# Reordering Pool's work, the prologue and the slot of an attention kernel

**Profiler page.** One profiled execution on the slowest core, in us unless ns is written; L12 is line 12 of the kernel. 1 busy time (PEld: TensorE's weight loads), 2 busy tenths in 40 slices (PEclk: granted clock), 3 DMA queues, 4 the chain that ended last, 5 costly groups with the idle time before them and its releaser, 6 DMA issues.

```text
span 556.2 us, 12795 instructions
## 1 busy us (share of the span) xinstructions
PE 477.9 (86%) x4656; PEld 244.9 (44%) x4656; DVE 439.1 (79%) x1123; ACT 390.2 (70%) x731; POOL 211.6 (38%) x435
## 2 busy tenths in 40 slices
PE   2984667795999799799979997997999999999566
PEld 1442223352555355445535543554455554443422
DVE  5878584884899699779959995997799899867573
ACT  1863332684899699689959995996899777888043
POOL 5910139774424453333335334433333450120030
PEclk9998556577999899889979997999899999999758
DMA  4007898689949587695959595776859540000011
GB/s 120 1 1 218 246 354 290 205 264 314 285 132 312 169 279 234 193 272 169 312 172 335 155 283 186 244 236 191 276 160 324 175 156 4 4 2 1 0 38 39
DMA packets 82281, 102.18 MB, mean 184 GB/s; under 512 B 4890, under 2 KB 78330, under 8 KB 82218
## 3 DMA queue, kind: packets, MB, share of 16 engines
q1 hardware_dynamic: 81426, 100.86, 58.0%
q10 hardware_dynamic: 792, 0.50, 0.4%
HBM read 61.52 MB, written 39.44 MB: 182 GB/s over the span
## 4 chain that ended last, share of the span: by engine, by line
PE 54%; DMA 15%; DVE 13%; POOL 7%; ACT 5%; issue 4%; SPq 1%; DVEq 0%; ACTq 0%; POOLq 0%
PE ps L1331 15%; DMA bias<-qe_dram 11%; PE ps L1308 9%; PE ps L1317 9%; PE ps L1291 7%; PE ps L1201 4%; DVE far_max L1074 2%; DVE score_copy L1071 2%; POOL bias L668 2%; ACT probs L857 2%; PE ps L1272 2%; DMA qe_dram<-qe_stage 2%; DMA k<-k_rows 2%; POOL bias L664 1%; DVE bias L984 1%
## 5 line engine op out<-in xcount | busy, mean ns | idle before, releaser
L857 ACT ACTIVATE probs<-ps 128x512 f32<-128x512 f32 x512 | 279.2, 614 | 65.5 <-PE ps L1317 64.8
L1074 DVE TENSOR_REDUCE far_max<-ps 128x1 f32<-128x512 f32 x256 | 174.4, 687 | 35.2 <-PE ps L1291 33.7
L1291 PE MATMUL ps<-k,q 48*128 48x512 bf16 (+3 forms) x704 | 192.4, 348 | 10.0 <-DVE far_max L1074 5.3
L1308 PEld LDWEIGHTS ps<-ident,bias 64*128 64x128 f32 x1408 | 127.6, 143 | 121.1 <-ACT probs L857 93.4
L1071 DVE CUSTOM_DVE_ANT_0 score_copy<-ps,bias 128x512 bf16<-128x512 f32 x256 | 166.1, 685 | 14.7 <-PE ps L1291 10.1
L1317 PE MATMUL ps<-q,k 51*128 51x128 bf16 (+3 forms) x896 | 177.1, 296 | 0.0
L1308 PE MATMUL ps<-ident,bias 64*128 64x64 f32 x1408 | 163.2, 237 | 6.6 <-ACT qe_stage L850 5.6
L1331 PE MATMUL ps<-probs,v_all 128*32 128x512 f32 x1024 | 142.0, 628 | 1.8 <-ACT probs L857 1.6
L664 POOL TENSOR_SCALAR_AFFINE_SELECT bias<-bias 128x384 f32<-128x384 f32 (+1 forms) x64 | 37.1, 580 | 172.7 <-DMA bias<-qe_dram 172.7
L850 ACT COPY qe_stage<-ps 128x512 f32<-128x512 f32 x128 | 73.8, 584 | 38.6 <-PE ps L1272 31.6
L1317 PEld LDWEIGHTS ps<-q,k 51*128 51x128 bf16 x896 | 73.8, 102 | 0.0
(11 more groups left out here) (102 smaller groups left out, 363.1 us busy)
## 6 DMA issues: line engine op xcount, KB each, us to landing
bias<-qe_dram SPq DMA_DIRECT2D x64, 768.0 KB, 7.0
qe_dram<-qe_stage SPq DMA_DIRECT2D x64, 512.0 KB, 8.7
q<-q_rows SPq DMA_DIRECT2D x32, 192.0 KB, 5.6
k<-k_rows SPq DMA_DIRECT2D x32, 102.0 KB
bias<-in_x SPq DMA_DIRECT2D x2, 512.0 KB, 6.0
out<-bias SPq DMA_DIRECT2D x4, 256.0 KB, 2.5
q_rows<-bias SPq DMA_DIRECT2D x1, 768.0 KB, 3.6
q_rows<-late_rows SPq DMA_DIRECT2D x1, 768.0 KB, 8.5
```

Of the source, the lines that this page charges most:

```text
L857: act.activation(probs[:, 4 * (n % 2) + t, :], ps[:, from_bank, :], ACT.Exp).then_inc(t_freed, 1)
L1074: dve.tensor_reduce(far_max[:, par, tile:tile + 1], ps[:, from_bank, :], AX_X, ALU.max).then_inc(s_freed, 1)
L1291: yield pe.matmul(out, q_set[rows, s, h, P * qt:P * qt + P], keys, start=True, stop=True)
L1308: yield pe.matmul(out_all[:, h, 64 * i:64 * i + 64], bias[rows, s, h, qt, w:w + P], ident[rows, 64 * g:64 * g + 64], is_transpose=True, st ...
```

**Old kernel.**

| | before |
|---|---|
| time, median of 3 runs | 556.95 us (556.83 to 557.96) |
| profiled execution, its time / its span | 558.27 us / 556.2 us |
| PE busy | 477.9 us (86%) |
| VectorE (DVE) busy | 439.1 us (79%) |
| ScalarE (ACT) busy | 390.2 us (70%) |
| Pool busy | 211.6 us (38%) |
| mean granted clock of TensorE | 0.891 |
| DMA | 102.18 MB, 184 GB/s over the span |

**Task.**

```python
def attn(x):                        # B=2, T=1024, H=16 heads, G=4 groups of keys, hd=8
    q, k, v = heads(x @ Wq.T), repeat(x @ Wk.T), repeat(x @ Wv.T)
    q = q * hd ** -0.5
    scores = einsum('bhqd,bhkd->bhqk', q, k)
    dist = clip(pos[None, :] - pos[:, None], -127, 127) + 127
    bias = einsum('bhqd,kqd->bhqk', q, E[dist])
    return einsum('bhqk,bhkd->bhqd', softmax(scores + bias), v) @ Wo.T

def ffn(x):                         # M=64 channels of INNER=16 hidden units
    s = x @ Win + bin_
    h = relu(s[..., None] * W1 + b1)
    return (einsum('btmh,mh->btm', h, W2) + b2) @ Wout + bout

x = x + 0.5 * ffn(layernorm(x))
x = x + attn(layernorm(x))
x = x + 0.5 * ffn(layernorm(x))
```

**Modification.** Pool makes the parts of the maxima of unit v + 1 before it fixes the last two bias quarters of unit v + 2, and its prologue has another order. PE turns the maxima at the start of slot 6 of a unit in place of the end of slot 5 (for the last unit it stays), weighs values at the end of a slot in place of ahead of its last tile, and turns outputs one slot later. The first score tile of a slot is interleaved with a `qe` product, the next two with the first two exponent tiles, the last with the last one. In the prologue, keys of the first group are loaded by two transfers in place of four, stores of `qe` go ahead of loads of queries, two stores of unit 3 stand between the stores of the second batch's parts, and the second batch's steps have other slots.

```diff
+def turned_in(n):
+    if n == SLOTS + 1:
+        return UNITS - 1
+    return n // QT - 1 if n % QT == 2 and QT < n < SLOTS else None
+def parted_in(n, t):
+    if t == 3 and n + 3 == SLOTS - QT:
+        return UNITS - 1
+    return (n + 2) // QT if t == 0 and (n + 2) % QT == 0 and 0 <= n + 2 < SLOTS - QT else None
...
 # DMA queue, prologue
-            load_k(0, 0)
-            load_k(0, 1)
-            load_q(2)
+            for base in (0, HB):
+                sp.dma_start(k_set[base:base + KM, 0, :, :], k_rows[0, :, :, 0, :]).then_inc(k_loaded[0], 16)
...
-            load_q(3)
             for quarter in range(4):
                 store_qe(1, quarter)
+            load_q(2)
+            load_q(3)
...
             for i in range(3):
+                if i == 1:
+                    store_qe(3, 0)
+                if i == 2:
+                    store_qe(3, 1)
...
             load_skewed(2, 1)
-            store_qe(3, 0)
...
                 if v + 3 < UNITS:
-                    store_qe(v + 3, 1)
+                    if v:
+                        store_qe(v + 3, 1)
                     store_qe(v + 3, 2)
...
 # Pool
             for quarter in range(4):
+                fix(0, quarter)
+            for quarter in range(4):
                 keep_last(1, quarter)
-            for quarter in range(4):
-                fix(0, quarter)
...
-            for quarter in range(4):
+            for quarter in range(2):
                 fix(1, quarter)
             for quarter in range(4):
                 keep_last(2, quarter)
             max_rests(0)
             rests_of_parts()
+            for quarter in range(2, 4):
+                fix(1, quarter)
...
-                if v == 0:
-                    max_rests(1)
+                if v + 1 < UNITS:
+                    max_rests(v + 1)
                 if v + 2 < UNITS:
                     for quarter in range(2, 4):
                         fix(v + 2, quarter)
-                if 0 < v and v + 1 < UNITS:
-                    max_rests(v + 1)
...
 # ScalarE, slot(n)
+                if n > QT and n % QT == 1:
+                    copy_out(n // QT - 1)
-                if n == -S_LEAD + 1:
-                    xn_t_copy(3)
-                if n == -S_LEAD + 3:
+                if n == -S_LEAD + 5:
                     shift_k(1)
-                if n == -S_LEAD + 4:
+                if n == -3:
                     cut(0)
-                if n >= QT and n % QT == 0:
-                    copy_out(n // QT - 1)
+            xn_t_copy(3)                  # ahead of the slots
...
 # VectorE: FAR[6:9] in place of FAR[6:8] between moments(3) and normalised(3)
-                if n == -S_LEAD:
-                    xn_t_copy(3)
-                if n == -S_LEAD + 5:
+                if n == -S_LEAD + 8:
                     place_v(1)
+            xn_t_copy(3)                  # ahead of the slots
...
 # PE, slot(n)
+                if parted_in(n, 0) is not None:
+                    max_to_rows(parted_in(n, 0))
-                for j in staged_in(n):
+                staged = staged_in(n)
+                for j in staged[:-1]:
                     qe(j)
+                together(qe_products(staged[-1]) if staged else iter(()), scored(0, n % 2))
...
                 for t in range(4):
                     if t == 3:
-                        if 1 <= n <= SLOTS:
-                            weigh(n - 1)
-                        if (n + M_LEAD) % QT == 0 and 0 <= n + M_LEAD < SLOTS:
-                            max_to_rows((n + M_LEAD) // QT)
-                        if n % QT == 1 and n > QT:
-                            outputs_to_rows(n // QT - 1)
+                        if parted_in(n, 3) is not None:
+                            max_to_rows(parted_in(n, 3))
+                        if turned_in(n) is not None:
+                            outputs_to_rows(turned_in(n))
...
-                    together(n, t)
+                    together(turned(t), scored((1, 2, None, 3)[t], 1 - t % 2) if t != 2 else iter(()))
                     second_batch(n, t)
-                if n == -S_LEAD:
-                    transposes(3)
+                if 1 <= n <= SLOTS:
+                    weigh(n - 1)
...
 # PE, ahead of the slots
             widen(1)
-            qe(8)
-            qe(9)
-            for i in range(FAR_FIRST, len(FAR)):
+            for i in range(FAR_FIRST, FAR_NEXT):
                 far(i)
-                if i >= len(FAR) - 6:
-                    qe(i - len(FAR) + Q_FIRST)
+            for j in range(8, Q_FIRST):
+                qe(j)
+            for i in range(FAR_NEXT, len(FAR)):
+                far(i)
+            transposes(3)
```

More of the change, by code:

```diff
@@ L62 @@
 Q_LEAD = 27
-M_LEAD = 3
 Q_FIRST = 16
@@ L85 @@
 FAR = tuple((sc, t) for sc in range(QT) for t in (2, 3))
-FAR_FIRST = 6
+FAR_FIRST, FAR_NEXT = 6, 9
 def staged_in(n):
@@ L135, in rings @@
                 t_entry(("exp", n, t), banks)
+            if parted_in(n, t) is not None:
+                s_next(("max", parted_in(n, t)))
             if t == 3:
-                if (n + M_LEAD) % QT == 0 and 0 <= n + M_LEAD < SLOTS:
-                    s_next(("max", (n + M_LEAD) // QT))
-                if n % QT == 1 and n > QT:
+                if turned_in(n) is not None:
                     if n < XNT_SLOT:
-                        s_next(("out", n // QT - 1))
+                        s_next(("out", turned_in(n)))
                     else:
-                        s_entry(("out", n // QT - 1), LATE_BANK)
+                        s_entry(("out", turned_in(n)), LATE_BANK)
                 if n in (AT_SLOT + 2, AT_SLOT + 3):
@@ L897, in slot @@
                     xn_t_copy(4)
-                if n >= QT and n % QT == 0:
-                    copy_out(n // QT - 1)
             for j in range(Q_FIRST):
                 stage_qe(j)
-            for n in range(-S_LEAD, SLOTS + 1):
+            xn_t_copy(3)
+            for n in range(-S_LEAD, SLOTS + 2):
                 slot(n)
@@ L1117, in slot @@
                 for t in range(4):
+                    if parted_in(n, t) is not None:
+                        max_parts(parted_in(n, t))
                     if t == 3:
[L1119 to L1122, removed]
+                        if turned_in(n) is not None:
+                            normalise(turned_in(n))
                         if n in (AT_SLOT + 2, AT_SLOT + 3):
@@ L1148, in _ @@
             moments(3, x1_of[1])
-            for sc, t in FAR[FAR_FIRST:FAR_FIRST + 2]:
+            for sc, t in FAR[FAR_FIRST:FAR_NEXT]:
                 score_max(sc, t)
             normalised(3, x1_of[1])
-            for sc, t in FAR[FAR_FIRST + 2:]:
+            for sc, t in FAR[FAR_NEXT:]:
                 score_max(sc, t)
+            xn_t_copy(3)
             for n in range(-S_LEAD, SLOTS + 2):
@@ L1237, in second_batch @@
             def second_batch(n, t):
[L1239 to L1245, removed]
+                if t != 1:
+                    return
+                if n + S_LEAD in (1, 2):
+                    project_q(1, [n + S_LEAD - 1])
+                if n + S_LEAD in (3, 4):
+                    project_k(1, [n + S_LEAD - 3])
+                if n + S_LEAD in (5, 6):
+                    first = 4 * (n + S_LEAD - 5)
+                    project_v(1, range(first, first + 4))
             pe.wait_ge(ident_ready, 1)
@@ L1261, in _, with qe_products @@
             hidden_sum(1, range(PE_FIRST, PE_UNITS[1]))
-            def qe(j):
+            def qe_products(j):
                 entry = T_AT["qe", j]
@@ L1271, in qe @@
                 for i in range(2):
-                    last = pe.matmul(ps[:, entry[1], QEW * i:QEW * i + QEW], q_set[rows, s, h, P * (qt + i):P * (qt + i) + P],
-                                     e_rows[rows, :], start=True, stop=True)
+                    yield pe.matmul(ps[:, entry[1], QEW * i:QEW * i + QEW], q_set[rows, s, h, P * (qt + i):P * (qt + i) + P],
+                                    e_rows[rows, :], start=True, stop=True)
+            def qe(j):
+                for mm in qe_products(j):
+                    last = mm
                 last.then_inc(t_filled, 1)
@@ L1283, in scores @@
                 if sc % (2 * QT) == 0 and t == (0 if sc else 2):
-                    pe.wait_ge(k_loaded[ks], 16 * K_LOADS * (u // 2 // KSETS + 1))
+                    pe.wait_ge(k_loaded[ks], 16 * K_LOADS * (u // 2 // KSETS + 1) - (32 if ks == 0 else 0))
                 wait_bank(pe, entry)
@@ L1361, in project_out, with together @@
                 last.then_inc(done, 1)
-            def together(n, t):
-                turned = exponents(n, t) if 0 <= n < SLOTS else iter(())
-                scored = scores(n + S_LEAD, t, 1 - t % 2) if t in scored_in(n) else iter(())
+            def together(turned, scored):
                 last_turned = last_scored = None
@@ L1383, in slot, with scored, turned @@
             def slot(n):
-                for j in staged_in(n):
+                def scored(t, g):
```

(8 more changed lines are left out.)

**Predicted.** PE, VectorE and ScalarE were taken as nearly full at 2.72 us a slot, with PE's stalls for the maxima breaking the rhythm. 556.95 - 32 (stalls and half clock) - 4 (prologue) = 521 us, range 510 to 535.

**Effect.** Change in run time: -8.9%.

The changed kernel takes 509.17 us (median of 4 runs, 508.74 to 509.62), beside 557.46 us for the kernel before in the same session (median of 4, 556.83 to 564.38): ratio 0.9108, interval 0.9035 to 0.9181. That is 48 us less; 36 us less were forecast, and the time lies just under the range of 510 to 535.

A forecast was written before the change was run, and what follows sets the result against it.

The forecast's parts named there:

- main cause: Middle of the run: PE waits at the transposition of the maxima because Pool first fixes two load-delayed bias quarters; 17.5 us.
- The quarters fixed later: Pool's bias fixing, moved behind the maxima: not needed until about four slots later, so not the next wait.
- The size of the stalls: PE's waits for the maxima in seven units: 17.5 us, all removed, plus 15 us of half clock; together 32 us.
- half clock: PE after each wait for the maxima: at least 2.1 us a stall lost, seven times, 15 us.
- the score tiles' new places in a slot: Order within a slot: counted as nothing, because the work of each engine is the same.
- the prologue's stores: Prologue: unit 3's stores move ahead in the queue; PE's single 5.6 us wait on the staging copy mostly goes, 4 us.
- The rival: Third exponent tile without a score tile, and later weighing, lengthen 128 slots by 0.3 us; about 560 us; slower 0.06.

**Why the prediction was right in its main cause and too small in its sum.**

**The main cause was right.** The prediction said that PE waits for the maxima because Pool first fixes two bias quarters, which wait for a late load. The kernel is faster above all because Pool now makes the parts of the maxima before that fixing. With that order alone the kernel before took 527.8 us in place of 558.82, 31.0 us of the 48, and PE's waits for the maxima fell from 17.5 us to 0.3. The quarters fixed later did not become a new wait, as forecast.

**The size of the stalls was a little too large.** The prediction took seven stalls, each with at least 2.1 us of half clock behind its wait, 32 us together. Only five were long, one in each second unit (a unit is eight slots, a slot one block of 128 keys): waits of 2.9, 3.3, 3.1, 3.7 and 3.6 us, 16.6 together; the other two lasted 0.5 and 0.3 us, and the granted clock stayed at 1.00 behind them. The five units took 28.1 us more than undisturbed ones, so 11.5 us, or 2.3 a stall, came from what followed the wait. Behind a wait of 3.3 us PE's granted clock was 0.50 from 234.7 to 239.9 us, and eight products took 1.86 us, beside 1.00 at the clock of 1.00 from 195 to 217 us. The Trainium skill, TensorE: Matmul & The Clock Gate, section "HAM oscillation — how this bites in real kernels", describes a kernel that pays for the lowered clock anew at every wait of PE. The trace agrees: in the 5 us or so behind each of the five long waits the mean granted clock was 0.67 once and 0.50 four times.

**The step that failed: that the score tiles' new places in a slot, and the moves around them, count as nothing because each engine's work is the same.** The work is the same, yet an undisturbed unit of eight slots went from 22.53 to 21.73 us, 8.9 us over eleven units. PE's waits could not show this room, as PE counts as busy almost throughout (21.93 of 22 us from 195 to 217 us). The room was on ScalarE: a gap of mostly 0.17 us in every slot ahead of the fourth exponential, in ScalarE's timeline, and in the page before as 64.8 us that the exponentials waited for PE over the whole span, the stalls among them. PE put 1.07 us of weighing (the products of probabilities and values) between the third and the fourth exponent tile, and ScalarE ran dry. With the weighing at the end of the slot and the score tiles in their new places ScalarE's five operations run without a gap in most slots, in 2.57 us in place of 2.72. ScalarE's idle time in a unit fell from 1.6 to 0.9 us, nearly all of what the unit gained; the 0.9 is left where PE turns outputs and maxima. Neither part gives the gain by itself: in the changed kernel a unit took 24.63 us with the weighing put back, 22.82 with the score tiles put back, 23.0 with both put back and 21.73 with neither, and ScalarE was idle for 3.6, 2.0, 2.1 and 0.9 us of it. So the two parts together are worth 1.3 us a unit, of which the rest of the change takes back 0.5. Why PE, busy throughout, gets the same products done sooner in the new order stays open, and so does why the product of queries and positions reaches ScalarE late when it stands alone behind the weighing; that it does is read from the waits.

**The second step mis-sized: the prologue's stores, counted as 4 us of a PE wait of 5.6.** Their place gave 8.5 us: from the first exponential to the first copy of the outputs 34.40 us before, 25.93 after, 25.96 in the kernel before with the stores moved alone, and 35.65 in the changed kernel with the stores put back alone (one run). The prediction had reckoned the lowered clock behind the stalls of the maxima but not behind this one: before, PE's granted clock was 0.50 from 132 to 140 us, at the end of the wait and behind it.

**The rival was not idle.** The prediction's strongest way to the other side was that the exponent tile without a score tile beside it, and the later weighing, lengthen the slot. Together they shorten it. But the new places of the score tiles with the old place of the weighing do lengthen it, by 24.63 - 23.0 = 1.6 us a unit: that kernel took 550.41 us, 8 us less than the kernel before, and had lost most of what Pool's order and the stores give.

Added up: forecast 32 for the stalls, 4 for the prologue, 0 for the rhythm; measured 28.1, 8.5 and 8.9, and 2.9 in small pieces, some of which Pool's order alone gives too. The rhythm and the stores are 13.4 us beyond the forecast and the small pieces 2.9; that the stalls were 3.9 too large makes the sum miss by 12 only, and that part of its nearness is luck.

**What to carry to other kernels.**

Where several engines are over 90% busy in lockstep, look at the timeline of each for a small gap that comes back in every round: here the shorter rhythm, from a gap of some 0.17 us a slot on ScalarE, was worth as much as the stores of the prologue (8.9 and 8.5 us), and no list of PE's waits showed it. In an engine that works its list in order, put short work that others wait for ahead of long work that itself waits for a load, when what the long work makes is needed later. Try two reorderings of one loop together and apart: here the later weighing alone shortened a unit by 0.2 us, the new places of the score tiles alone lengthened it by 1.6, and both together shortened it by 1.3.

**What was not expected of the hardware.**

The place of the weighing in PE's list, with the same instructions on every engine, moved a unit from 21.73 to 24.63 us, 13%, with the granted clock at 1.00 in that stretch (250 to 400 us).
